# A decoder kernel: query products by one weight matrix with masked copies, a separate step for the second score product, and the normalisation on VectorE

### What is the reference?

```python
def attention(q, k, v, wq, wk, wv, heads):
    qh = (q @ wq).reshape(B, S, heads, dh)
    kh = (k @ wk).reshape(B, S, heads, dh)
    vh = (v @ wv).reshape(B, S, heads, dh)
    scores = einsum('bqhd,bkhd->bhqk', qh, kh) / sqrt(dh)
    attn = softmax(scores, axis=-1)          # 16 heads of 8, or 8 heads of 16
    return einsum('bhqk,bkhd->bqhd', attn, vh).reshape(B, S, 128)

def _layernorm(x, g, b):
    mu, var = mean(x, -1), mean((x - mu) ** 2, -1)
    return (x - mu) / sqrt(var + eps) * g + b
```

### Which lines change?

- Queries: one product by the whole query matrix (`q0`, `q1`, `q2` and the cells' `q` are one matrix of 128 columns each). ScalarE copies it out 2 or 4 times, each time scaled per partition by a mask of 0 and 1 (`heads8`, `heads16`). The separate bank of queries for 16 heads is gone; in the first cross attention VectorE now reads the shared bank first and signals `keys_read`.
- The second score product is a step of its own, `scores_T`, between `scores` and `turn_m`; it claims the four banks, which `probs` then completes.
- `norm` runs on VectorE instead of GpSimd.
- `wait_once` leaves out a wait for a value which that engine has waited for already in the same body.
- The estimates of `engine_times`, the weights `URGENCY` and the places `SPLIT` are changed, so the order of steps on all engines is made anew.

```diff
-for _name, _n in (("out", 256), ("q0", 512), ("k0", 128), ("v0", 128), ("o0", 128), ("gate", 8),
-                  ("q1", 512), ("k1", 128), ("v1", 128), ("own", 128), ("q2", 256),
+for _name, _n in (("out", 256), ("q0", 128), ("k0", 128), ("v0", 128), ("o0", 128), ("gate", 8),
+                  ("q1", 128), ("k1", 128), ("v1", 128), ("own", 128), ("q2", 128),
...
     def attention(a):
         yield ("qkv", a, 1)
         yield ("scores", a, 1)
-        yield ("turn_m", a, 1)
+        yield ("scores_T", a, 2)
+        yield ("turn_m", a, 2)
         yield ("probs", a, 1)
         if a.causal:
             yield ("causal_p", a, 1)
...
-        if what.cell is not None:
-            return ("pe", 0, 0.86), ("act", 1.09, 1.05)
-        return {0: (("pe", 0, 1.3), ("act", 0.65, 1.05), ("dve", 0.8, 0.6)),
-                1: (("pe", 0, 1.3), ("act", 1.09, 0.93)), 2: (("pe", 0, 0.86), ("act", 1.09, 1.05))}[what.n]
+        return {0: (("pe", 0, 0.65), ("dve", 0.88, 0.54), ("act", 0.6, 1.3)),
+                1: (("pe", 0, 0.65), ("act", 0.88, 1.8))}.get(what.n, (("pe", 0, 0.65), ("act", 0.88, 1.2)))
     if kind == "scores":
         return {0: (("pe", 0, 1.7), ("dve", 2.09, 2.35)), 1: (("pe", 0, 0.8), ("dve", 1.16, 2.48))}.get(
             what.n, (("pe", 0, 0.42), ("dve", 0.71, 1.37)))
     if kind == "probs":
-        return {0: (("pe", 0, 1.65), ("act", 2.05, 2.42)), 1: (("pe", 0, 1.65), ("act", 2.05, 2.06))}.get(
-            what.n, (("pe", 0, 0.85), ("act", 1.17, 1.21)))
+        return {0: (("pe", 0, 0.8), ("act", 1.2, 2.42)), 1: (("pe", 0, 0.8), ("act", 1.2, 2.06))}.get(
+            what.n, (("pe", 0, 0.42), ("act", 0.74, 1.21)))
+    if kind == "scores_T":
+        return ("pe", 0, 0.85 if wide else 0.43),
     if kind == "pv":
         return {0: (("pe", 0, 0.8), ("act", 1.13, 0.6)), 1: (("pe", 0, 1.6), ("act", 2.0, 0.6))}.get(
...
     if kind == "norm":
-        return ("pool", 0, 0.35),
+        return ("dve", 0, 0.34),
     if kind == "turn_x":
         return (("pe", 0, 0.1), ("act", 0.31, 0.46 if what in AFFINE else 0.27)) + (
             (("~pool", 0.04, 0.46 * len(BACKGROUND[what])),) if what in BACKGROUND else ())
...
-    elif kind == "qkv" and what.heads == 16:
-        yield ("queries", what.n, s)
-        yield (kind, what.n, s)
     elif kind in ("qkv", "turn_m", "pv", "turn_v", "turn_o", "project"):
         yield (kind, what.n, s)
-    elif kind in ("scores", "probs"):
+    elif kind in ("scores", "scores_T"):
         for j in range(what.groups):
-            yield (kind, what.n, s, j)
+            yield ("scores" if kind == "scores" else "probs", what.n, s, j)
     elif kind == "experts_up":
         yield ("up_g", s, what)
...
         return [(0.0, 1, (j + 1) / 4) for j in range(4)]
-    if kind == "probs":
-        return [(0.1 * j, 1, (j + 1) / 4) for j in range(4)]
+    if kind == "scores_T":
+        return [(0.1 * j, 2, 1.0) for j in range(4)]
     if kind == "qkv" and what is CROSS0:
-        return (0.0, 1, 1.0), (0.86, 2, 1.0)
-    if kind == "qkv" and what is SELF1:
-        return (0.0, 1, 0.5), (0.86, 1, 1.0)
+        return (0.0, 2, 0.8),
     if kind == "conv":
         return (0.0, 2 if what == 0 else 3, 1.0),
     if kind in ("mixer_out", "own_out", "lin2", "gate") or (kind == "project" and what.cell is None):
...
-URGENCY = dict(dt=10, gated=-10, scores=20, probs=-10, ssd_out=-5, lin1=-10, experts_down=-20)
+URGENCY = dict(z=40, causal_p=5, dt=10, turn_o=5, turn_x=10, ssd=40)
 
 
 
 ITEMS = list(chain())
 INDEX = {item[:2]: k for k, item in enumerate(ITEMS)}
-SPLIT = [INDEX[at] for at in (("qkv", CELLS[2]), ("qkv", CELLS[0]), ("qkv", CROSS1), ("qkv", SELF1))]
+SPLIT = [INDEX[at] for at in (("qkv", CELLS[0]), ("own_out", None), ("qkv", SELF1), ("gate", None))]
...
             held["z", s] = held.pop((s, k))[0]
+        elif kind == "probs" and engine == "act":
+            taken = held.pop((s, INDEX["scores_T", what], what))
+            for j, b in enumerate(taken):
+                bank_free[b] = at + (j + 1) / 4 * t
+        elif kind == "scores_T":
+            held[s, INDEX[kind, what], what] = held.pop((s, k))
         elif kind != "dt" and (s, k) in held:
...
 
+            reached = {}
+
+            def wait_once(eng, signal, n):
+
+                if reached.get(signal.num, 0) < n:
+                    eng.wait_ge(signal, n)
+                    reached[signal.num] = n
+
             def arrived(eng, job):
 
                 b, n = body.turn[job]
-                eng.wait_ge(bank_full[b], n)
+                wait_once(eng, bank_full[b], n)
                 return bank[b]
 
             def read_out(ins, job):
...
                     b, n = body.turn[job]
-                    eng.wait_ge(bank_read[b], n)
+                    wait_once(eng, bank_read[b], n)
 
             def with_me(kind, what, s):
 
...
                         else:
                             src_k = src_v = x_T(s) if a is SELF1 else ctx_T[:, s, :]
                             wait_read(pe, ("turn_x", {CROSS0: "x1", SELF1: "x3", CROSS1: "xa"}[a], s))
                             if a is CROSS0:
                                 if is_new((kind, what), s):
                                     pe.wait_ge(ctx_loaded[s], 48)
-                            wq = [w(f"q{n}")[:, m * P:(m + 1) * P] for m in range(a.per_group)]
-                            wk, wv = w(f"k{n}"), w(f"v{n}")
-                        if a.heads == 16:
-                            b = claim(("queries", n, s))
-                            for m in range(4):
-                                ins = mm(b[:, m * TOK:(m + 1) * TOK], wq[m], source)
-                            filled(ins, ("queries", n, s))
-                            b, o = claim((kind, n, s)), 0
-                        else:
-                            b, o = claim((kind, n, s)), 2 * P
-                            for m in range(2):
-                                mm(b[:, m * TOK:(m + 1) * TOK], wq[m], source)
-                        mm(b[:, o:o + a.keys], wk, src_k)
-                        filled(mm(b[0:a.keys, o + P:o + P + DM], src_v, wv), (kind, n, s))
+                            wq, wk, wv = w(f"q{n}"), w(f"k{n}"), w(f"v{n}")
+                        b = claim((kind, n, s))
+                        mm(b[:, 0:TOK], wq, source)
+                        mm(b[:, P:P + a.keys], wk, src_k)
+                        filled(mm(b[0:a.keys, 2 * P:2 * P + DM], src_v, wv), (kind, n, s))
                     elif kind == "scores":
 
                         wait_read(pe, ("qkv", n, s))
-                        if a.heads == 16:
-                            wait_read(pe, ("queries", n, s))
                         jobs = [(kind, n, s, j) for j in range(a.groups)]
                         to = []
...
+                    elif kind == "scores_T":
+
+                        wait_read(pe, ("qkv", n, s))
+                        for j in range(a.groups):
+                            strip = slice(a.strip * j, a.strip * (j + 1))
+                            to = claim(("probs", n, s, j))
+                            mm(to[0:a.keys, 0:a.per_group * TOK], keys_T(s)[strip, 0:a.keys],
+                               queries_T(s, a)[strip], stop=False)
                     elif kind == "probs":
 
                         jobs = [(kind, n, s, j) for j in range(a.groups)]
-                        to = []
-                        for j, job in enumerate(jobs):
-                            strip = slice(a.strip * j, a.strip * (j + 1))
-                            to.append(claim(job))
-                            mm(to[j][0:a.keys, 0:a.per_group * TOK], keys_T(s)[strip, 0:a.keys],
-                               queries_T(s, a)[strip], stop=False)
+                        to = [bank[body.turn[job][0]] for job in jobs]
                         wait_read(pe, ("turn_m", n, s))
                         for m in range(a.per_group):
                             for j, job in enumerate(jobs):
...
-                    elif kind == "qkv" and what is CROSS0:
-                        b = arrived(act, ("queries", what.n, s))
-                        for m in range(4):
-                            ins = act.activation(queries_T(s, what)[:, m, :], b[:, m * TOK:(m + 1) * TOK], ACT.Identity,
-                                                 bias=col("bq0", m))
-                        read_out(ins, ("queries", what.n, s))
                     elif kind == "qkv":
+
                         a, job = what, (kind, what.n, s)
-                        if a is SELF1:
-                            b = arrived(act, ("queries", a.n, s))
-                            read_out(act.activation(queries_T(s, a), b[:].rearrange("p (m t) -> p m t", m=4), ACT.Copy),
-                                     ("queries", a.n, s))
-                            b, o = arrived(act, job), 0
-                            act.activation(keys_T(s), b[:, 0:TOK], ACT.Copy)
+                        b = arrived(act, job)
```

(101 more changed lines are left out.)

2 lines of the change are left out of this document (1 added, 1 removed).

### Where does the old version spend its time?

How to read it: one execution, slowest core, us unless ns; L and a number is a source line. 1 busy time by engine, 2 the same in 40 slices (tenths; PEclk the granted TensorE clock), 3 DMA queues, 4 the chain that set the end, 5 groups by cost and what they waited for, 6 DMA issues and landing times. The chain is left out here.

```text
span 7119.0 us, 193365 instructions
## 1 busy us (share of the span) xinstructions
PE 6111.4 (86%) x74851; PEld 4985.6 (70%) x74851; DVE 4400.2 (62%) x15011; ACT 4291.3 (60%) x12545; POOL 3805.2 (53%) x5065
## 2 busy tenths in 40 slices
PE   5888888888888888898888988889888888888887
PEld 4776777767777777677776777767777777777776
DVE  6558476574755747567475664747658476574753
ACT  4457475665756657566574655747566475665754
POOL 4546546364563645646456464654746546364561
PEclk8899999999999999899998999999899999999998
DMA  2000000000000000000000000000000000000000
GB/s 82 2 6 4 5 4 2 7 3 6 4 2 7 3 6 4 5 4 3 6 4 5 5 2 6 4 5 5 2 6 4 5 4 2 7 3 6 4 2 3
DMA packets 57330, 44.71 MB, mean 6 GB/s; under 512 B 30328, under 2 KB 55296, under 8 KB 55680
## 3 DMA queue, kind: packets, MB, share of 16 engines
q1 hardware_dynamic: 56320, 31.22, 1.6%
HBM read 27.00 MB, written 4.19 MB: 4 GB/s over the span
## 5 line engine op out<-in xcount | busy, mean ns | idle before, releaser
L821 PE MATMUL bank<-big 32*128 32x128 f32 (+6 forms) x20006 | 1509.6, 346 | 250.5 <-DVE big L1565 80.7
L1565 DVE SCALAR_TENSOR_TENSOR big<-bank,cols,big 128x127 f32<-128x127 f32 (+2 forms) x6144 | 1618.0, 345 | 52.1 <-ACT big L1187 52.0
L1642 DVE TENSOR_REDUCE top_score<-bank 128x2 f32<-128x256 f32 (+3 forms) x2304 | 939.6, 471 | 912.3 <-PE bank L821 909.4
L821 PEld LDWEIGHTS bank<-big 32*128 32x128 f32 (+3 forms) x20006 | 985.6, 194 | 540.3 <-issue 267.5
L1394 POOL TENSOR_TENSOR tanh_v<-tanh_v,big 128x512 f32<-128x512 f32 x768 | 987.7, 1286 | 559.2 <-ACT tanh_v L1198 444.3
L1395 POOL TENSOR_TENSOR big<-tanh_v,big 128x512 f32<-128x512 f32 x768 | 975.7, 1270 | 60.2
L1348 POOL TENSOR_SCALAR rstd<-mv 128x1 f32<-128x1 f32 x640 | 152.9, 239 | 1559.6 <-DVE mv L1517 1433.0
L1187 ACT ACTIVATE big<-bank,cols 128x128 f32<-128x128 f32 x2048 | 771.3, 468 | 260.6 <-PE bank L821 259.4
L1280 ACT ACTIVATE big<-bank 128x256 f32<-128x256 f32 (+2 forms) x2048 | 674.8, 417 | 349.2 <-PE bank L821 349.0
L821 PE MATMUL bank<-big,cell_w 128*128 128x128 f32 x3840 | 647.1, 304 | 104.9 <-issue 67.5
L821 PE MATMUL bank<-x_in_T,in_w 128*128 128x128 f32 x4608 | 695.5, 298 | 45.3 <-DVE big L1565 15.8
(11 more groups left out here) (177 smaller groups left out, 10946.4 us busy)
## 6 DMA issues: line engine op xcount, KB each, us to landing
x_in_T<-in_x_T SPq DMA_DIRECT2D x64, 64.0 KB, 3.0
big<-in_prep SPq DMA_DIRECT2D x1, 4096.0 KB
x_N<-in_x SPq DMA_DIRECT2D x64, 64.0 KB, 1.9
out_x<-y SPq DMA_DIRECT2D x64, 64.0 KB, 1.6
ctx_T<-in_ctx_T SPq DMA_DIRECT2D x64, 60.0 KB, 2.3
in_w<-in_w_in SPq DMA_DIRECT2D x1, 2320.0 KB
up_w<-in_up SPq DMA_DIRECT2D x1, 2048.0 KB
misc_w<-in_misc SPq DMA_DIRECT2D x1, 1860.0 KB
```

The costliest lines, as they stand in the source:

```text
L821: return pe.matmul(o, lhsT, rhs, start=start, stop=stop, skip_group_check=True)
L1565: ins = dve.scalar_tensor_tensor(out=v[:, t, back:], in0=b[:, t * P:(t + 1) * P - back], scalar=col("taps", TAPS * ch + TAPS - 1 - back), ...
L1642: read_out(dve.tensor_reduce(tops(s, a, j), b, AX, ALU.max), job)
```

### What were the times without the change?

| | us |
|---|---|
| median of 3 runs | 7106.34 |
| lowest, highest | 7104.47, 7122.68 |
| the profiled execution, its own time | 7120.76 |
| its span in the profile | 7119.0 |
| VectorE busy | 4400.2 |
| ScalarE busy | 4291.3 |
| GpSimd busy | 3805.2 |

### What was expected?

The prediction took TensorE to bound the kernel and summed 207 + 30 + 20 - 40 = 217 us less, from 7106 to about 6890 us, with a range of 6750 to 7040.

### Did it help?

The edit cost 6.2% of the run time.

| | us |
|---|---|
| before, median of 4 runs | 7105.59 |
| after, median of 4 runs | 7550.77 (7533.45 to 7563.37) |
| ratio | 1.0619, 95% interval 1.0592 to 1.0646 |

The account below looks back on a forecast made before the run.

Parts of the forecast that it names:

- TensorE bounds the kernel, so what leaves its queue leaves the span: Whole kernel: TensorE is busy 6111.4 of 7119.0 us, so work leaving its queue should leave the span almost whole.
- 207 us for the products, at 0.249 us each: Attentions and cells: removing 832 query products, priced like the experts' products at 0.249 us, saves 207 us.
- 30 us back from the norm on VectorE: Norm moved from GpSimd: TensorE's 208.4 us idle behind it shrinks by up to 65 us, 30 counted.
- 20 us gained by filling the wait for the maxima, with wide bounds: Attention: the separate second score product fills the wait for the maxima; with the new order it gains 20 us.
- way to the other side: Attention banks held until exponents starve other slots: TensorE idle grows by a third, 7200 us; slower overall had chance 0.10.
- 40 us for the masked copies: ScalarE query copies: one of 599 ns becomes four of about 369 ns, some 60 us more work, costing 40 us.

### Why was the prediction wrong?

The prediction said 6890 us, 217 us less; the change made the kernel 445 us slower, 7550.77 us.

**Main cause.** The second score product, as a step of its own ahead of the maxima, takes four of the seven PSUM banks earlier, and the scheduler makes the order of all steps around that. With this one step put back behind the maxima, and everything else as changed, the kernel took 7172.04 us in place of 7550.77: 379 of the 445 us. From the first matmul of the second product to the first correction the four banks are now held for 461 bank-us a trip (banks times microseconds, for one round of the loop over the four sequences), against 119 before; 342 bank-us over a trip (the trace repeats itself every 460 us) is three quarters of a bank that nobody else can have. TensorE's idle time ahead of the mixer's input products, which need nothing but a loaded input and a free bank, was 45.3 us before, 132.7 us after the change and 77.6 us with the step put back. Taking one bank out of the ring of the kernel that has the product put back cost 415 us (7172.04 to 7587.30).

**"TensorE bounds the kernel, so what leaves its queue leaves the span": false.** This is the step that carried the sum. With the 832 query products replaced by masked copies, as in the change, and the order and banks left as they were, the kernel took 7134.46 us against 7120.00 us for the kernel before beside it, a ratio of 1.0021 (1.0012 to 1.0031). Busy time fell by 102 us, idle time rose by 118 us. The forecast for this part was 167 us less, 207 for the products and 40 back for the copies. No run took the products out without adding the copies, so how much of the loss is the copies' stays open. The 86% of the page was read as 86% of a capacity. In the trace a matmul of the experts lasts 278 ns in the mean, but there are 4,096 of them in 510.2 us, one every 125 ns: the records of neighbours overlap, and a busy TensorE need not be a full one. The Trainium skill says in "Perfetto Trace Analysis", section Identifying the Most-Contended Engine, that the matmul busy share is not a good measure of how close TensorE is to its limit, as its instructions are pipelined, and that the busy share of weight loads (with the arithmetic done) is to be used instead. This case's trace agrees so far: weight loads were busy 70% of the span before and 65% after, while the matmul share stood at 86% and 85%. What held the kernel instead, as far as the runs show: the order of steps (two lines of weights and places cost 239 us in the kernel before) and the banks (one fewer cost 415 us).

**"207 us for the products, at 0.249 us each": count and price were right for TensorE's own rows, and did not reach the span.** In the same run the two groups that held the products lost 210 us, 0.253 us a product. The other groups took about 108 us more, so the whole busy time fell by 102 us; the granted clock fell from 0.927 to 0.915, which is 174 us more at 1.2 GHz. The time that the span gave back was none.

**"30 us back from the norm on VectorE": the idle time did fall, by more.** TensorE's wait behind the norm went from 208.4 to 88.7 us. No run changed the norm alone, so what this was worth to the span is open; in the whole it was lost among new waits.

**"20 us gained by filling the wait for the maxima, with wide bounds": the term with the wrong sign.** Filling that wait is worth something: with the banks claimed as early but the matmuls issued late, in the same order, the kernel was 189 us slower, and TensorE's idle time ahead of the turned maxima was 371.9 us where it had been 84.8. The early claim of the banks, with the order made around it, cost more: that kernel was 568 us slower than the one with the step put back (7740.20 and 7172.04 us). So the separate step, counted together with the new order as a gain of 20 us, measured a loss of 379 us. The prediction named exactly this as its way to the other side, at 7200 us, "TensorE's idle time grows by a third". Idle time grew by only 15% (1008 to 1158 us). The other 292 us came as busy time, which the prediction did not foresee, 832 products fewer notwithstanding: 1618 us at 1.2 GHz in place of 1039, and product and corrections no longer overlapping (at one place in the traces 1.15 us together, 1.08 + 0.73 us apart).

**"40 us for the masked copies": not the cause.** One masked copy with a bias takes 462 ns, where the prediction counted about 369. ScalarE's busy time grew by 128 us in the run with the query change alone, twice the 60 us counted, and the time by 14 us, with the saved products in it.

**The order made anew was passed over.** Of the change's last point, new weights and places for the scheduler, the prediction said nothing beyond the 20 us. Those two lines alone, in the kernel before, took 7358.98 us (ratio 1.0338). In the changed kernel putting the old ones back gave 7536.71 us, no cure. And with the new ones kept and only the second score product put back the kernel took 7172.04 us. So the loss of the whole is no sum of parts, and weights have to be judged together with the kernel that they order.

**What stays open.** Every run in which the chain, the weights or the ring differ has another order of steps on every engine, so "held banks" includes the order that the scheduler makes under them. How much of the 379 us is waiting for a bank proper, and how much a worse order, no run tells apart; the rows of the input products and of the experts' first products, which wait for a bank alone, show 65 us more of it (93.2 to 158.4 us). With one bank fewer they show only 27 us more (120.4 us) where the kernel took 415 us more, so these rows are a small part of what a bank costs, and the rest is not shown. The Trainium skill, "Perfetto Trace Analysis", section Optimization Strategy, says that the same gap coming back on an engine can mean too little SBUF or PSUM for the next tile. The rows of the input products agree with it. The largest gap stands behind ScalarE's exponents (112.8 us, 228 times; 6.9 us before), and that row alone does not tell whether TensorE waited for the probabilities or for the bank that the exponents had read out. The norm on VectorE, the waits left out and the scheduler's new estimates were not run alone; the kernel with all of them and the product put back is 0.8% slower than the one before, so together with the query change and the new weights they gained nothing.

### What carries over to other kernels?

Count what an early start holds, not only what it fills: bank-time (banks x time from first write to last read) before and after, against banks x trip time. Where several sequences share a few banks, a test with one bank fewer prices it in one run. Such a run has an order of its own, so read it as a price for bank and order together. To see waits for a bank alone, look at the idle time ahead of products whose inputs are there long before. And before a saving on the busiest engine is counted in full, ask whether that engine's share is throughput or exposed latency: here 832 products less in an unchanged order, with the copies that replaced them, were worth nothing.

### What was not expected of the hardware?

- A ScalarE copy of 128 columns takes 369 ns with a per-partition bias, 373 ns with a per-partition scale alone and 462 ns with both; the plain copy of the turned activations takes 284 ns. The Trainium skill, "ScalarE: Activation LUTs", section What ACT_TABLE_LOAD costs, says that each such operand adds about 93 ns; the trace agrees (462 - 369 = 93).
- The granted clock differed with the order of the work and the waits in it, on one core and with the same matmuls: 0.907 with the second product put back, 0.893 with it ahead of the maxima, 0.888 with one bank fewer, 0.873 with the banks claimed early and the matmuls late. That is 1334 us at 1.2 GHz in the first and 1972 us in the last (2 x 0.127 x 7763).
- In the changed kernel the norm takes 497 ns in the mean when it writes `x_N` and 348 ns when it writes the large buffer, for the same shape on VectorE. The cause was not looked for.
